# Products on zeros in the first four iterations of an attention and expert kernel

### What does this kernel compute?

```python
def xattn(q, k, v, gamma):              # q: layernorm(x), k = v = ctx; B 64, D 64, L 256
    qh, kh, vh = (z.reshape(B, 8, 8, 256) for z in (q, k, v))
    qk = jnp.einsum('bhdq,bhdl->bhql', qh, kh) / jnp.sqrt(8)
    return gamma * jnp.einsum('bhql,bhdl->bhdq', softmax(qk), vh).reshape(B, 64, 256)

def ffn(x):                             # 4096 tokens of 256, 32 experts of 96, top 8
    masked_w = masked_routing(x @ gate_w.T)     # softmax over the 8 best, 0 elsewhere
    g = jnp.einsum('th,eih->tei', x, w_gate_proj)
    u = jnp.einsum('th,eih->tei', x, w_up_proj)
    return jnp.einsum('tei,ehi->th', silu(g) * u * masked_w[:, :, None], w_down_proj)

x = x + jnp.tanh(g_xattn[0]) * xattn(layernorm(x), ctx, ctx, gamma)
x = x + jnp.tanh(g_ffn[0]) * ffn(layernorm(x))
```

### What does the change do?

The numbers of products on zeros change, and one more place gets some. Behind the first deviation there are 12 instead of 5, and behind the first part of the queries 4 instead of 3. In each half of iterations -2 and -1 there are 7 instead of 0, and in each half of iterations 0 and 1 there are 3 where there was no call. That is 7 + 1 + 28 + 12 = 48 more products of 128x128 by 128x256. All else is as it was.

```diff
--- before.py
+++ after.py
@@ -46,7 +46,7 @@
 
 
 TURNED = (2, 3, 0, 1)
-AWAKE = (20, 5, 3, 0)
+AWAKE = (20, 12, 4, 7, 3)
 
 
 def f32(ap):
@@ -1019,8 +1019,8 @@
             keep_awake(AWAKE[2])
             for it in range(FIRST, STEPS):
                 both_scores(it, 0)
-                if it < 0:
-                    keep_awake(AWAKE[3])
+                if it < 2:
+                    keep_awake(AWAKE[3 if it < 0 else 4])
                 if pair_at(it) is not None:
                     turn_results(pair_at(it))
                 if tile_at(it, ATTENDED) is not None:
```

### Where does the old version spend its time?

How to read it: one execution, slowest core, us unless ns; L and a number is a source line. 1 busy time by engine, 2 the same in 40 slices (tenths; PEclk the granted TensorE clock), 3 DMA queues, 4 the chain that set the end, 5 groups by cost and what they waited for, 6 DMA issues and landing times. The chain is left out here.

```text
span 179.5 us, 3596 instructions; the slowest of 8 cores (176.7 to 179.5 us)
## 1 busy us (share of the span) xinstructions
PE 165.0 (92%) x1304; PEld 133.8 (75%) x1304; DVE 138.3 (77%) x245; ACT 99.8 (56%) x197; POOL 83.1 (46%) x87
## 2 busy tenths in 40 slices
PE   7467999999899899899989999999999999999991
PEld 7345655655656666799978888888888888888891
DVE  5478959989899878477884688888888888874453
ACT  3427868988998887556446444444444444453210
POOL 5459999948709625010004444555555554440000
PEclk9955569999999999999999999999999999999999
DMA  4882379999420321100000422333200000000003
GB/s 118 190 252 77 117 163 286 381 375 393 171 88 4 94 84 36 53 4 2 0 0 4 148 93 67 109 105 94 88 4 0 0 0 2 5 0 0 0 0 117
DMA packets 10353, 16.71 MB, mean 93 GB/s; under 512 B 1504, under 2 KB 6880, under 8 KB 10336
## 3 DMA queue, kind: packets, MB, share of 16 engines
q1 hardware_dynamic: 9616, 15.97, 28.8%
q10 hardware_dynamic: 720, 0.53, 1.0%
HBM read 13.60 MB, written 0.52 MB: 79 GB/s over the span
## 5 line engine op out<-in xcount | busy, mean ns | idle before, releaser
L433 POOL TENSOR_TENSOR w_lo<-ws,w_hi 128x768 fp32r<-128x768 f32 x24 | 48.6, 2024 | 50.0 <-ACT w_hi L544 49.3
L645 DVE TENSOR_REDUCE mt<-bank 128x2 fp32r<-128x512 f32 x64 | 41.1, 682 | 5.9 <-PE bank L864 5.5
L968 PE MATMUL bank<-xh,w_hi 128*128 128x512 f32 (+1 forms) x120 | 42.6, 355 | 0.0
L968 PE MATMUL bank<-xl,w_hi 128*128 128x512 f32 (+1 forms) x120 | 41.9, 349 | 0.0
L968 PE MATMUL bank<-xh,w_lo 128*128 128x512 f32 (+1 forms) x120 | 41.7, 348 | 0.0
L768 DVE TENSOR_TENSOR hf<-su,wb 128x512 f32<-128x512 f32 (+1 forms) x30 | 38.8, 1296 | 0.1
L523 ACT ACTIVATE pr<-bank 128x512 f32<-128x512 f32 x64 | 35.1, 598 | 5.9 <-PE bank L876 5.4
L554 ACT ACTIVATE sl<-bank 128x512 f32<-128x512 f32 (+1 forms) x30 | 15.2, 511 | 40.5 <-PE bank L968 40.5
L760 DVE TENSOR_TENSOR su<-sl,bank 128x512 f32<-128x512 f32 (+1 forms) x30 | 17.3, 578 | 17.9 <-issue 9.1
L1008 PE MATMUL bank<-w_hi,ks 128*128 128x256 f32 x96 | 26.9, 281 | 0.7 <-DVE qs L752 0.7
L1008 PE MATMUL bank<-w_lo,ks 128*128 128x256 f32 x96 | 26.9, 280 | 0.0
(11 more groups left out here) (97 smaller groups left out, 217.6 us busy)
## 6 DMA issues: line engine op xcount, KB each, us to landing
ws<-in_w_all SPq DMA_DIRECT2D x24, 384.0 KB, 3.7
vals<-in_v_cols SPq DMA_DIRECT2D x3, 512.0 KB, 9.2
ks<-k_hi SPq DMA_DIRECT2D x6, 128.0 KB, 6.2
qs<-q_hi SPq DMA_DIRECT2D x6, 128.0 KB, 5.4
su<-in_qk_stack SPq DMA_DIRECT2D x4, 128.0 KB, 5.6
xin<-in_x_rows SPq DMA_DIRECT2D x4, 128.0 KB, 4.9
knat<-in_k_stack SPq DMA_DIRECT2D x3, 128.0 KB, 5.1
vals<-in_v_cols SPq DMA_DIRECT2D x1, 384.0 KB, 5.9
```

Of the source, the lines that this page charges most:

```text
L433: pool.tensor_tensor(w_lo[:, c % WEIGHT_RING, :], ws[:, c % STAGE_RING, :], f32(w_hi[:, c % WEIGHT_RING, :]), ALU.subtract).then_inc(w_lo_ ...
L645: dve.tensor_reduce(mt2[:, s % SCORE_RING, :, row], s_ps[(JOBS * s + j) % BANKS], AX_X, ALU.max, negate=True).then_inc(max_done, 1)
L968: last = pe.matmul(ps, w[:, r, col], x[:, k, tokens], start=(k == 0 and w is w_hi and x is xh), stop=(k == KT - 1 and w is w_lo))
```

### How fast was the old version?

| | before |
|---|---|
| median of 3 runs | 180.7 us |
| lowest and highest | 179.76 and 181.14 us |
| time of the profiled execution | 181.28 us |
| its span, slowest core (core 2) | 179.5 us |
| spans of the 8 cores | 176.7 to 179.5 us |
| mean granted TensorE clock of the cores | 0.943 to 0.961 |
| TensorE busy | 165.0 us (92%) |
| VectorE busy | 138.3 us (77%) |
| ScalarE busy | 99.8 us (56%) |
| GpSimd busy | 83.1 us (46%) |

### What was predicted before the run?

It took TensorE's order of work and clock to bound the start, then a nearly fixed query transfer near 38 us. About 1 us of net lead mostly became waiting, summing to -0.4 us: 180.3 us, range 178.5 to 182.3 us.

### What happened to the run time?

The kernel now needs 0.8% more time.

| | before | changed |
|---|---|---|
| median, lowest to highest | 180.49 us, 179.76 to 181.14 (11 runs) | 182.01 us, 181.13 to 182.57 (11 runs) |
| ratio changed/before, 95% interval | | 1.008, 1.0056 to 1.0104 |
| profiled execution: its time, slowest span | 181.28 us, 179.5 us | 182.57 us, 180.7 us (core 1) |
| spans of the 8 cores there | 176.7 to 179.5 us, mean 178.0 | 174.7 to 180.7 us, mean 178.4 |
| mean granted clock of the cores | 0.943 to 0.961 | 0.979 to 1.000 |

The changed kernel is 0.8% slower, 1.5 us. It is granted more of the clock than the kernel before, and the core that ends last still ends later: the cores now lie 6.0 us apart instead of 2.8. The profiled executions are no exception. Over 23 executions of the kernel before the mean span of the eight cores is 177.5 us and the longest 178.8 us; over 10 of the changed one they are 177.9 and 180.1 us.

What follows compares the result with a forecast made beforehand.

Steps and rivals of the forecast that it cites:

- The clock would come back, or never fall: TensorE's early iterations: granted clock, half from about 9 us, expected back at full by about 14 us or never falling.
- TensorE would be at the third tile of the attention, which began at 38 us, about 1 us sooner: Early iterations give back 2 to 3 us; net of the zero products, TensorE reaches that tile about 1 us sooner.
- the estimated 0.10 us: Time per added zero product at full clock: half of the early products' 0.19 us; 28 take about 2.8 us.
- There it would meet a transfer that hardly moves: Low query parts, issued at 30.07 us, waited for 0.42 us: issue up to 0.8 us earlier or 0.2 us later.
- The lead would turn into a longer wait, at no further cost, since the stages behind run at the full clock already: At the third tile's transfer the 1 us lead mostly becomes a longer wait; the whole change sums to -0.4 us.
- The slow way that the prediction named: Half clock to 17 us, 28 products delay by some 3 us, 12 add 1 us: 182.5 us; over 1% slower 0.21.
- priced as pure cost: The 12 products of iterations 0 and 1: 1.2 to 2.3 us, with hardly any wait to fill.

### Why was the prediction wrong: the wait that swallowed the lead also took the clock?

The kernel was forecast to become 0.4 us faster and became 1.5 us slower, 182.01 instead of 180.49 us.

**The clock would come back, or never fall: right.** On its slowest core the kernel before had half the clock from about 9 to about 26 us. With 48 more products on zeros all eight cores are granted 1.00 from 10 to 34 us.

**TensorE would be at the third tile of the attention, which began at 38 us, about 1 us sooner: right in direction, too small.** On the slowest cores it came at 34.5 instead of 37.6 us, 3.1 us sooner, and on the mean of the eight cores 2.1 us sooner. That was so although each zero product cost more than the estimated 0.10 us: seven of them set back the next scores by 10.14 - 9.12 = 1.02 us, 0.15 us each. (The estimate halved the 0.19 us of the early products, as if those had run at half the clock; the profile shows 1.00 for them.) The waits for maxima and for ScalarE that TensorE has anyway took up many of the products: from 10 to 17 us it stood idle for 2.67 of 7 us before and for 0.37 us after.

**There it would meet a transfer that hardly moves: right.** The low parts of the queries of that tile are put in place by a transfer issued at 29.85 instead of 30.07 us, and TensorE waits for it for 2.87 instead of 0.42 us. With these transfers issued ahead of the expert weights the wait goes, and the same change brings 1.95 us (178.29 against 180.24 us). That is the gain that was made and lost.

**The lead would turn into a longer wait, at no further cost, since the stages behind run at the full clock already: this step failed.** They ran at the full clock before because TensorE made no such pause there. A pause of 2.4 to 2.9 us on three cores was followed by half the clock from 37 to 43 us. On the slowest core the wait itself ended 0.67 us sooner than before (37.38 instead of 38.05 us), but work that took 4.24 us then took 6.08 us, 1.84 us more: the sum had put this term at nothing. The two make +1.17 us, and the slowest span is 1.2 us longer. This is the main cause of the slowdown. Two measurements bear it out. In the same execution a core that went on 0.2 us sooner than another, and kept the clock, ended 2.2 us ahead of it. And with the pause filled with 20 more products on zeros, and the transfer where it was, the clock stayed at 1.00 and the kernel took 180.93 instead of 182.01 us, which is 1.0011 (0.9981 to 1.0041) of the kernel before.

By the Trainium skill, "TensorE: Matmul & The Clock Gate", section "HAM oscillation — how this bites in real kernels", a wait for a DMA in which the array idles can send the clock back to its half state, so that the work behind the wait starts slow. This trace agrees with the direction: 2.87 us of waiting on a transfer, then a granted clock of 0.50. Which wait is followed by a fall it does not settle: one of 0.93 us was, one of 1.94 us was not. The Trainium skill also has the remedy, in "DMA: Bandwidth & Descriptors", section "Rules for kernel authors": issue a transfer early and wait on it late. That agrees too, with 178.29 us once the issue stood 3.7 us sooner.

**The slow way that the prediction named was another one.** It had the clock stay at half to 17 us and the 28 products of the first two iterations delay the first of them by 3 us, for 182.5 us. The time came near that, but neither happened, so the nearness is luck. The 12 products of the next two iterations, which it priced as pure cost, also hold the clock: without them it fell at about 20 us on the slowest core, and the kernel took 181.87 us, about the same.

**The slowest core sets the time, and the change made the cores unequal.** The mean span of the eight cores was 178.0 us before and 178.4 us after, the slowest 179.5 and 180.7 us. The core without a wait ended at 174.7 us, 2 us ahead of any core of before. The cores whose transfer came late lost the lead, and most of them the clock, and one of them sets the time.

**Open.** The transfer itself took 7.0 to 8.4 us (mean 7.7) from issue to landing on the eight cores of the changed kernel, and 5.8 to 7.9 us (mean 6.5) in the one profiled execution of the kernel before, so that on the mean it landed about 1 us later. With the wait filled it took 6.2 to 7.9 us. On the slowest cores it landed sooner, not later, but how much it adds to the waits of the others, and why it took longer, was not tested.

### What carries over to other kernels?

Before making an engine faster ahead of a transfer, look at how long it waits there and at what issues the transfer. Where it already waits, here for 0.42 us, and the issue does not move, a lead made earlier is lost. On TensorE a wait can be dearer than its length, since the clock can fall in it: here 2.87 us of waiting was followed by 1.84 us of slower work. So where a wait is lengthened, price the work behind it at the half clock too. With several cores, read the slowest: more granted clock on average is of no use if one core gets a long pause.

### What did the hardware show that was not expected?

- The length of the pause alone did not decide the fall. After 0.93 us of waiting core 0 had 0.50 from 37 to 40 us; after 1.94 us core 5 kept 1.00.
- At the start the profile shows a granted clock of 1.00 from the first microsecond, yet 19 early products on zeros took 0.19 us each, where 20 of them at 1.00 later took 2.65 us, 0.13 us each. What made the early ones slower is not shown.
- Twelve small products more or less decided whether the clock stayed. With them (core 1) TensorE was busy for 6.63 us from 10 to 17 us and 4.99 us from 17 to 22 us, and had 1.00; without them (core 6) it was busy for 6.63 and 4.51 us, and the clock fell. Another core without them was busy for as little, 4.51 us from 17 to 22 us, and kept 1.00 up to 34 us, so the busy time does not explain it alone.
